# Bias of the graph convolution and residual added by TensorE in PSUM, ReLU and output taken from there by ScalarE

### What is the reference?

```python
# layer 0: x = x + relu((adj_norm @ relu(layernorm(x))) @ W.T + b)      x: 8192x128, adj: 8192x8192
# layer 1, with h = relu(layernorm(x)):
g = jax.nn.relu(adj @ h @ gcn_w + gcn_b)
g = (g - mu) * lax.rsqrt(var + EPS) * ln_g + ln_b
xz = g @ w_in                       # then convolution over 4 rows, SiLU, projections, softplus
...                                 # dA, dBu: 8192 x 256 channels x 16 states
hst = dAt * hst + dBut              # scan over the 8192 rows
y = (ys + u * D_skip) * jax.nn.silu(z)
return x + y @ w_out
```

### What does the change do?

TensorE gets one f32 matmul of 512 columns ahead of the graph convolution's four (a row of ones by the bias row, repeated four times) and one of 512 columns ahead of the output's eight (the identity by the residual input). ScalarE's ReLU reads PSUM, where it read the sum from SBUF; ScalarE also copies the output from PSUM. VectorE's two additions are gone. Each happens once per chunk, 16 times in all. Both steps of ScalarE now free the shared PSUM bank.

```diff
+        ones_row = sb("ones_row", [1, P])
...
+            nc.gpsimd.memset(ones_row[:, :], 1.0).then_inc(consts_done, 1)
...
-                k = chunk_at(g, BIAS)
-                if k is not None:
-
-                    dve.wait_ge(misc_full, misc_at["gcn", k] + 1)
-                    if k:
-                        dve.wait_ge(misc_full, misc_at["tr", k - 1] + 1)
-                    nc.vector.tensor_tensor(gbuf, rows(misc_of("gcn", k), CT),
-                                            gb_sb[:, :].unsqueeze(1).to_broadcast([P, CT, F]), ALU.add)\
-                        .then_inc(misc_free, 1)
...
                     dve.wait_ge(normed, NORM_C + k)
-                    dve.wait_ge(relu_done, k + 1)
+                    evacuated(dve, "gcn", k)
...
-                k = chunk_at(g, RESIDUAL)
-                if k is not None:
-                    dve.wait_ge(misc_full, misc_at["out", k] + 1)
-                    dve.wait_ge(x1t_in, 16 * (k + 1))
-                    nc.vector.tensor_tensor(x1t, rows(misc_of("out", k), CT), x1t, ALU.add)\
-                        .then_inc(misc_free, 1)
...
                     m_ps = use_misc(("gcn", k))
+                    nc.tensor.matmul(m_ps, ones_row[0:1, :], gb_sb[0:1, :].unsqueeze(1).to_broadcast([1, CT, F]),
+                                     start=True, stop=False)
                     for t in range(CT):
                         c = k % CPS * T + t * P
                         last = nc.tensor.matmul(m_ps[:, t * F:(t + 1) * F], s1[k // CPS % 2][:, c:c + P],
-                                                gw_sb[:, :], start=True, stop=True)
+                                                gw_sb[:, :], start=False, stop=t == CT - 1)
...
                     m_ps = use_misc(("out", k))
+                    pe.wait_ge(x1t_in, 16 * (k + 1))
+                    nc.tensor.matmul(m_ps, ident[:, :], x1t.rearrange("p a b -> p (a b)"), start=True, stop=False)
                     for t in range(CT):
                         for h in range(HALVES):
                             last = nc.tensor.matmul(m_ps[:, t * F:(t + 1) * F], yg[:, h, t * P:(t + 1) * P],
-                                                    wo_sb[:, h, :], start=h == 0, stop=h == HALVES - 1)
+                                                    wo_sb[:, h, :], start=False, stop=(t, h) == (CT - 1, HALVES - 1))
...
-                    evacuated(act, "gcn", k)
-                    nc.scalar.activation(gbuf, gbuf, ACT.Relu).then_inc(relu_done, 1)
+                    act.wait_ge(misc_full, misc_at["gcn", k] + 1)
+                    if k:
+                        act.wait_ge(misc_full, misc_at["tr", k - 1] + 1)
+                    nc.scalar.activation(gbuf, rows(misc_of("gcn", k), CT), ACT.Relu).then_inc(misc_free, 1)
...
                 if k is not None:
+                    evacuate(("out", k), x1t.rearrange("p a b -> p (a b)"))
                     evacuated(act, "out", k)
                     act.dma_start(rows(out[:, k * T:(k + 1) * T], CT), x1t).then_inc(out_done, 16)
```

More of the change, by code:

```diff
@@ L321, in build @@
         misc_free = sem("misc_free")
-        relu_done = sem("relu_done")
         halo_done = sem("halo_done")
@@ L447, in power @@
                 if m == 0:
-                    pool.wait_ge(consts_done, 3)
+                    pool.wait_ge(consts_done, 4)
                 else:
@@ L512, in constants @@
                 dve.wait_ge(weights_in, 16 * n_weights)
-                dve.wait_ge(consts_done, 3)
+                dve.wait_ge(consts_done, 4)
                 for r, c in ((0, 0), (RANKS, 0), (LOW, LOW)):
@@ L762, in product @@
                 return last
-            pe.wait_ge(consts_done, 3)
+            pe.wait_ge(consts_done, 4)
             def diagonal(i):
```

### Where does the old version spend its time?

The page is one execution under the profiler, slowest core; times in us unless marked ns, Lnnn a source line. Parts: engine busy times, 40 slices in busy tenths (PEclk is TensorE's granted clock), DMA queues, the critical chain, the costliest instruction groups (busy, mean ns, idle before and its releaser), DMA issues.

```text
span 2629.1 us, 21933 instructions
## 1 busy us (share of the span) xinstructions
PE 2242.3 (85%) x6864; PEld 1272.3 (48%) x6864; DVE 2075.4 (79%) x2079; ACT 978.3 (37%) x1696; POOL 1067.6 (41%) x461
## 2 busy tenths in 40 slices
PE   0347889999999999999999988888989888886776
PEld 0222444444448888888885434444434443443333
DVE  7889988887536666666653599999999999999997
ACT  0100000000015555554552455555545554555552
POOL 0000000000000000000000399999999999998554
PEclk9968889999999999999999999999999999997898
DMA  9999999889766665565547656565556565651221
GB/s 391 396 423 417 419 405 385 357 365 364 253 243 235 220 215 213 200 216 195 194 163 273 228 208 224 209 216 208 212 206 221 203 224 194 216 209 64 73 73 52
DMA packets 108323, 643.00 MB, mean 245 GB/s; under 512 B 14224, under 2 KB 15024, under 8 KB 42672
## 3 DMA queue, kind: packets, MB, share of 16 engines
q1 hardware_dynamic: 92160, 604.02, 60.6%
q10 hardware_dynamic: 16048, 37.57, 4.0%
HBM read 625.28 MB, written 16.25 MB: 244 GB/s over the span
## 4 chain that ended last, share of the span: by engine, by line
PE 54%; DVE 24%; DMA 9%; issue 8%; ACT 3%; DVEq 0%; SPq 0%; ACTq 0%
PE ps L841 21%; PE ps L759 14%; DMA ring<-adj 9%; PE ps L881 9%; DVE ps L677 7%; DVE arena L692 5%; DVE arena L584 4%; PE ps L959 3%; DVE ring L692 3%; PE ps L910 2%; PE ps L902 1%; DVE parts L718 1%; PE ps L963 1%; PE ps L921 1%; DVE arena L726 1%
## 5 line engine op out<-in xcount | busy, mean ns | idle before, releaser
L452 POOL TENSOR_TENSOR rstd<-base,minus_half 128x8 f32<-128x8 f32 (+1 forms) x40 | 84.7, 2117 | 1422.4 <-DVE base L504 813.2
L841 PE MATMUL ps<-adj_parts,h_parts 128*128 128x512 f32 x2592 | 593.4, 390 | 2.9 <-ACT adj_parts L1055 1.9
L881 PE MATMUL ps<-ring,diag_h 128*128 128x512 f32 x1152 | 562.1, 623 | 0.9 <-DVE arena L664 0.9
L584 DVE TENSOR_TENSOR arena<-arena,ring 128x2048 f32<-128x2048 f32 x208 | 476.9, 2293 | 90.8 <-DMA ring<-adj 79.1
L841 PEld LDWEIGHTS ps<-adj_parts,h_parts 128*128 128x128 f32 x2592 | 484.7, 188 | 109.1 <-ACT adj_parts L1055 5.0
L759 PE MATMUL ps<-ring,arena 128*128 128x512 f32 x928 | 433.4, 627 | 59.0 <-DMA ring<-adj 58.9
L692 DVE TENSOR_TENSOR_SCAN arena<-arena,state,ps 128x512 f32<-128x512 f32 x312 | 382.4, 1267 | 29.5 <-ACT arena L1130 9.7
L468 POOL TENSOR_TENSOR arena<-arena 128x1024 f32<-128x1024 f32 x156 | 377.5, 2431 | 67.7 <-ACT state L1122 67.6
L881 PEld LDWEIGHTS ps<-ring,diag_h 128*128 128x128 f32 x1152 | 228.0, 200 | 251.7 <-issue 246.8
L601 DVE TENSOR_TENSOR adj_parts<-ring,adj_parts 128x1024 fp32r<-128x1024 f32 x216 | 264.0, 1224 | 94.7 <-ACT adj_parts L1055 84.1
L1130 ACT ACTIVATE arena<-arena,a_sb 128x512 f32<-128x512 f32 x512 | 338.3, 708 | 0.4
(11 more groups left out here) (93 smaller groups left out, 1970.2 us busy)
## 6 DMA issues: line engine op xcount, KB each, us to landing
ring<-adj SPq DMA_DIRECT2D x480, 1024.0 KB, 6.7
arena<-c_scratch SPq DMA_DIRECT2D x128, 512.0 KB, 4.1
diag_h<-adj SPq DMA_DIRECT2D x32, 1024.0 KB, 12.4
arena<-x ACTq DMA_DIRECT2D x16, 512.0 KB, 6.0
x_scratch<-arena ACTq DMA_DIRECT2D x8, 512.0 KB, 3.0
arena<-x_scratch ACTq DMA_DIRECT2D x16, 256.0 KB, 5.0
out<-arena ACTq DMA_DIRECT2D x16, 256.0 KB, 3.8
lower_scratch<-arena ACTq DMA_DIRECT2D x7, 512.0 KB, 2.9
```

What stands on the lines that cost most here:

```text
L584: nc.vector.tensor_tensor(acc, acc, v, ALU.add).then_inc(adds_done, 1)
L841: last = nc.tensor.matmul(acc[:, c, :], h_parts[:, blk % 2, layer, h_part, a * F:(a + 1) * F], adj_parts[:, buf, adj_part, c * MM:(c + 1) ...
L881: last = nc.tensor.matmul((acc_c if i else y_ps)[:, c, :], tile_of(h1, JT * s + a), blk[:, a * STRIP + c * MM:a * STRIP + (c + 1) * MM], s ...
```

### How long did it take before?

| what | value |
|---|---|
| time, median of 3 | 2634.03 us (2629.68 to 2637.1) |
| profiled execution: its own time, its span | 2630.88 us, 2629.1 us |
| mean granted TensorE clock | 0.948 |
| busy over the whole span: PE, DVE, ACT, POOL | 85%, 79%, 37%, 41% |
| 1450 to 1550 us: PE, DVE, ACT busy of 100 us | 90.68, 68.66, 53.06 |
| 1850 to 1950 us: PE, DVE, ACT busy of 100 us | 90.49, 93.11, 53.16 |
| 2350 to 2450 us: PE, DVE, ACT busy of 100 us | 75.90, 93.02, 51.12 |
| 2450 to 2550 us: PE, DVE, ACT busy of 100 us | 71.79, 94.61, 58.43 |
| PE at the `dt` product (L980), waited for the bias step (L701), 1450 us to the end | 42.2 us, 15 times, longest 3.2 |
| ACT at the state copy (L1122), waited for the residual step (L745) | 9.5 us, 9 times |

### What happened to the run time?

The kernel needs nearly the same time, 0.41% less.

| | before | after |
|---|---|---|
| time, median of 8 | 2633.34 us (2629.68 to 2637.1) | 2622.62 us (2613.63 to 2628.03) |
| ratio | | 0.9959, 95% interval 0.9945 to 0.9973 |
| span of the profiled execution | 2629.1 us | 2620.0 us |
| busy in the span: PE, DVE, ACT, POOL | 2242.3, 2075.4, 978.3, 1067.6 us | 2273.0, 2062.9, 986.8, 1067.2 us |
| pass C: from the add that opens it (L664, after L665) to the end | 1202.7 us | 1190.1 us |

The kernel is faster by 0.4%, some 11 us. Pass C is 12.6 us shorter in the profiled executions. The passes ahead of it, which the change leaves as they were, took 3.5 us more in this one (pass C opened at 1426.39 us before and at 1429.88 after).

A forecast was written before the change was run, and what follows sets the result against it. Pass C was taken as bound by VectorE and TensorE in turn. Savings of 10.7 (bias), 2 (residual), 9 (broadcast waits) and 1 (shorter chains), minus 11 for the residual's matmul, gave about 12 us less: 2622 us, between 2602 and 2641.

The forecast's parts named there:

- the bias half: Slot 13, where VectorE leads: the bias addition's 10.7 us should come out, besides what the sooner bank release gives.
- the residual half: Slot 9, where TensorE leads: saves 2 us in the last three chunks, the matmul costs 11 us in some 13 chunks.
- The gap ahead of the dt product: Slot 13: TensorE waited 42.2 us in 15 times for VectorE's addition; the bias matmul falls in this gap.
- The release: Slot 13: ScalarE frees the bank sooner, dt starts about 1 us sooner, half of VectorE's broadcast waits go, 9 us.
- the 1 us more from shorter chains to ScalarE: Pass C: shorter chains to ScalarE were counted on for another 1 us of gain.

The follow-up runs named there:

- the residual half alone: Kernel before, with TensorE adding the residual by the identity and ScalarE copying the output; the bias stays on VectorE: 2625.59 us, ratio 0.9975.
- the bias half alone: Changed kernel with the residual addition put back on VectorE; TensorE adds the bias and ReLU reads PSUM: 2627.87 us, ratio 0.9979.

### Why the prediction came out right in its total and wrong in its parts

**The total.** Forecast was 12 us less, 2622 us; measured were 10.7 us less, 2622.62 us. That the two agree is luck, as two misses of some 15 us each cancelled: the bias half was to give 20.7 us and, put into the kernel alone, gave 5.5; the residual half was to cost 9 us and, alone, gave 6.6.

**The residual, the step that failed in sign.** The prediction said that in slot 9 TensorE was full (34.00 of 34 us busy) and led, so that VectorE's 0.68 us would buy little and the added matmul would cost 0.86 us in 13 chunks. A full TensorE was not the sign of who led: VectorE was busy for 32.80 of the same 34 us. Slot 9 took 4.29 to 4.35 us in 8 of 11 chunks, which is a slot without a step, 3.71 us, and the addition; it took 3.72 us after the change, and with the residual half alone. What TensorE's row could not show is who waits for its product. Before, VectorE waited for the output product (6.0 us in all). With the matmul added but the addition left on VectorE, that wait grew to 13.2 us, and the kernel took 17.5 us more: where VectorE waits behind it, the matmul costs even more than the 11 us forecast. In the change only ScalarE waits for it, which had room: it was busy for about half of the time.

**The gap ahead of the dt product, right in kind.** The release was to bring the dt product forward by about 1 us and to cut VectorE's waits for the broadcast by 9 us. The waits fell from 17.2 to 8.2 us, and the dt product's own wait from 42.2 to 11.7. The product came forward by half of the forecast: counted from the start of slot 13 it began at 4.52 us before and at 4.03 in the mean after, as the bias matmul now stands ahead of it. The clock behind it hardly recovered, 0.57 before and 0.60 after. With the bank released as late as before, the change lost about 5.4 us of its gain; with it released early in the kernel before, and VectorE's addition kept and even made longer, the kernel gained 4.5 us. These two sizes are good to some 3 to 5 us. For the 1 us more from shorter chains to ScalarE the runs show no gain of its own; the waits for ScalarE's exponentials grew.

**The bias half, the term that was mis-sized.** Its 10.7 us of VectorE were added to the release's gain in full, 20.7 us in all, and 5.5 came out. They do not add: both are in slots 13 to 15, and there a chain sets the end in which, once it has begun, VectorE has no part: bias matmul, graph convolution, ReLU, dt product, table load, softplus, table load, exponentials, 9.3 us from the bias matmul to the scan in the chunk looked at. VectorE comes sooner and waits: 21.8 us for the exponentials, 14.9 before. Slots 13 to 15 together fell by 0.50 us a chunk: slot 13 by 0.58 and slot 14 by 0.76, and slot 15 grew by 0.84.

**The main cause of what was measured.** The change takes 21.6 us of VectorE's work out of slots that VectorE leads, and frees the shared bank sooner. About half of it comes back, mainly because ScalarE's chain ends the same slots and the prediction left it out. This was shown with GpSimd nearly idle (its products with C and sums over states done on one column in place of 512). There the change gained 7 us. With Exp in the place of Softplus as well, so that the chain needs neither of its two table loads, the change gained 20.8 us (16.9 in pass C of the profiled executions), though every added matmul was still there. In the whole kernel the waits point the same way: with the early release alone, and more work for VectorE, its waits for the exponentials went from 14.9 to 0.5 us and the kernel gained 4.5 us. With GpSimd at its full work the table loads were never taken away, so there the size rests on the slots: slot 15 grew by the same 0.84 us with GpSimd idle and with GpSimd at work.

**GpSimd, whose part is open.** The split step (two inputs in SBUF, slot 11) and the variance step (4 columns, slot 15) last until the running GpSimd instruction ends. In the change the split step went from a mean of 1490 to 1710 ns and the variance step from 644 to 867 ns; with GpSimd nearly idle they are 689 and 170. A chunk late in the pass shows it bare: slot 9 is 0.59 us shorter after the change, and the split step two slots on takes 2.19 us before and 2.78 after, so that both chunks take 68.0 us. The Trainium skill (SBUF — State Buffer, section "Who interferes with whom") says that a VectorE instruction with two SBUF inputs contends with a GpSimd instruction that reads SBUF, and that the shared ports are an exclusive lock; the trace agrees, as these split steps ended 0.55 us after the running GpSimd instruction's end, and so did all 15 in each trace that began beside one. How much of the whole loss is GpSimd's is not shown. It is not the limit by itself: with GpSimd nearly idle the change gained no more (7 to 8 us, against 10.7), and slot 11 still grew by 0.13 us a chunk, where it grew by 0.16 with GpSimd at work.

**The opening of the pass.** From the first product of the graph convolution's step to slot 0 it was 52.8 us and is 55.0, another 2.2 us of loss. With the residual half alone it stayed 52.8, and with the bias half alone it was 56.7, so it comes with the bias half.

### What carries over to other kernels?

Ask of each stretch not which engine is busiest but who waits for whose result: a matmul put ahead of a product costs its time where the leading engine waits behind that product, and little where only an engine with room does. When work is taken from the leading engine, look for the next chain that ends at the same place, here ScalarE's with two table loads, since the gain is cut off where that chain ends. A total that agrees proves no part of the sum; run the halves.

### What did the runs show of the hardware?

- One addition of 128x512 in f32 took 668 ns on VectorE with one input in PSUM and 2165 ns on average with both in SBUF, next to a GpSimd that was busy for 93 to 98 of every 100 us between 1500 and 2400 us. Moving an operand out of PSUM more than tripled it.
- A GpSimd instruction waits in turn: its pair of multiplies took 5.13 us beside VectorE's split step, where 4.67 us is usual: the second of the pair took 2.81 us in place of 2.35.
- A table load of ScalarE took 1.28 us each time, as the Trainium skill (ScalarE: Activation LUTs, section "What ACT_TABLE_LOAD costs") has it for the load, about 1283 ns. The same section adds a drain of about 1380 ns to a switch; here the traces differ: in the median of each of them a load began 0.02 us after the activation ahead of it had ended, and the next activation 0.01 us after the load's end, so a switch took 1.3 us.
- A matmul of f32 with a contraction of one row and 512 columns took as long as one of 128 rows: two records of 1.05 us in the chain beside two of 1.02 us for the identity's.
